# Reading of tokens: subtraction and sums moved to VectorE, another order of zero products and picking

**Trace summary.** The page is one execution under the profiler, slowest core; times in us unless marked ns, Lnnn a source line. Parts: engine busy times, 40 slices in busy tenths (PEclk is TensorE's granted clock), DMA queues, the critical chain, the costliest instruction groups (busy, mean ns, idle before and its releaser), DMA issues. The chain is left out here.

```text
span 1590.7 us, 32698 instructions
## 1 busy us (share of the span) xinstructions
PE 1451.4 (91%) x12350; PEld 938.1 (59%) x12350; DVE 1210.0 (76%) x2359; ACT 952.5 (60%) x2340; POOL 587.9 (37%) x612
## 2 busy tenths in 40 slices
PE   3699499999999999999878888699999799999997
PEld 2388267776766677777656666566665344444443
DVE  8898467777777777777715265369998899999996
ACT  7798378787888888787723143378885233233331
POOL 1000145544455555444500000037777533333332
PEclk9699689999999999999987899899999999999999
DMA  3033522333333332333262064457874344444443
GB/s 97 6 91 97 174 82 98 98 106 111 115 111 99 98 98 98 98 106 105 86 219 82 14 213 146 142 172 219 218 209 127 93 96 103 101 98 107 99 100 86
DMA packets 238093, 183.75 MB, mean 116 GB/s; under 512 B 168560, under 2 KB 169968, under 8 KB 237936
## 3 DMA queue, kind: packets, MB, share of 16 engines
q1 hardware_dynamic: 237936, 181.66, 39.8%
HBM read 94.37 MB, written 59.97 MB: 97 GB/s over the span
## 5 line engine op out<-in xcount | busy, mean ns | idle before, releaser
L1218 PE MATMUL al_ps<-w,al_xT 128*128 128x512 f32 (+2 forms) x1024 | 352.6, 498 | 0.0
L1218 PEld LDWEIGHTS al_ps<-w,al_xT 128*128 128x128 f32 x1024 | 193.1, 194 | 127.5 <-issue 107.3
L2376 POOL TENSOR_TENSOR ff_zq<-ff_z,ff_back 128x1024 bf16<-128x1024 fp8e4 x64 | 122.5, 1915 | 210.9 <-DVE ff_z L2400 210.9
L2342 ACT ACTIVATE ff_sg<-af_ps 128x1024 f32<-128x1024 f32 x64 | 65.5, 1024 | 148.8 <-PE af_ps L2425 148.8
L911 POOL TENSOR_TENSOR al_qv<-al_qv,al_qe 128x512 f32<-128x512 f32 x48 | 63.1, 1314 | 220.7 <-PE al_ps L1281 220.7
L2425 PE MATMUL af_ps<-wuT,xqT 128*128 128x512 bf16 x512 | 122.4, 382 | 6.8 <-DVE ff_z L2392 4.9
L2446 PE MATMUL af_ps<-wdT,ff_zT 128*128 128x512 bf16 x512 | 122.4, 382 | 5.6 <-DMA ff_zT<-ff_zq 5.6
L2425 PE MATMUL af_ps<-wgT,xqT 128*128 128x512 bf16 x512 | 121.9, 381 | 1.8 <-ACT ff_sg L2342 1.8
L2196 PE MATMUL af_ps<-ag_w,ag_aT 128*128 128x512 f32 x256 | 112.6, 593 | 1.7 <-ACT af_ps L2032 1.7
L896 POOL TENSOR_TENSOR al_qk<-al_r 128x512 f32<-128x512 f32 x64 | 82.4, 1288 | 69.3 <-DVE al_r L1093 69.0
L1045 ACT ACTIVATE al_p<-al_ps,al_mx 128x64 f32<-128x64 f32 x512 | 107.8, 355 | 0.0
(11 more groups left out here) (329 smaller groups left out, 3269.4 us busy)
## 6 DMA issues: line engine op xcount, KB each, us to landing
al_hx<-h_s SPq DMA_DIRECT2D x36, 256.0 KB, 2.7
o_s<-al_o SPq DMA_DIRECT2D x32, 272.0 KB, 2.2
h_s<-tk_w SPq DMA_DIRECT2D x16, 512.0 KB, 3.8
v_s<-al_v SPq DMA_DIRECT2D x32, 256.0 KB, 2.3
k_s<-al_kT SPq DMA_DIRECT2D x32, 256.0 KB, 2.4
q_s<-al_qT SPq DMA_DIRECT2D x32, 256.0 KB, 2.7
lt_k<-k_s SPq DMA_DIRECT2D x16, 512.0 KB, 4.9
lt_v<-v_s SPq DMA_DIRECT2D x16, 512.0 KB, 3.7
```

Of the source, the lines that this page charges most:

```text
L1218: ins = pe.matmul(out, xT[:, T, k], w[:, k, cols], start=False, stop=True, skip_group_check=True)
L2376: pool.tensor_tensor(zq[:, u].rearrange("p (k s) -> p k s", s=QB), z8[:, u].rearrange("p (k s) -> p k s", s=QB), back[:, u, :, None].to_br ...
```

**Timings so far.**

| what | us |
|---|---|
| median of 3 runs (lowest, highest) | 1593.46 (1586.12, 1595.72) |
| the profiled execution, its own time | 1592.48 |
| its span | 1590.7 |
| first and last instruction of the stage that is changed (zero operand, last picking) | 907.94, 986.05 |
| busy from 908 to 985: TensorE, VectorE, ScalarE | 63.25, 50.43, 32.82 |
| granted TensorE clock from 920 to 980, as a share | 1.00 |
| one exponential of 128x64, one read of its row sum (mean) | 0.312, 0.203 |
| one copy of the transposed weights, 64x256, on ScalarE (mean) | 0.378 |
| one normalising product, 128x256, on VectorE (mean) | 0.425 |

**Reference program.**

```
l2q = _split_heads(lmf @ w_l2t_q + b_l2t_q).reshape(B, H, Nb, M, DH)      # Nb = 4 blocks, M = 4 landmarks
ra = jax.nn.softmax(jnp.einsum('bhnmd,bhnsd->bhnms', l2q, kb) * scale, axis=-1)
ro = jnp.einsum('bhnms,bhnsd->bhnmd', ra, vb)
```

**Modification.** VectorE subtracts the maxima from the scores on the way from PSUM to the tile of weights, ScalarE takes one exponential over all 256 columns in place, and VectorE forms the row sums by a reduction ahead of the reciprocal. The next scores wait for the subtraction instead of the exponential. On VectorE, picking of the turn before comes right after normalising, then the next maximum and subtraction, then the queries of two turns ahead. On TensorE, all four zero products follow the next scores.

```diff
--- before.py
+++ after.py
@@ -1562,6 +1562,7 @@
         s_k, s_v = K.s_lt[0:2], K.s_lt[2:4]
         s_zero, s_ql, s_sc, s_max, s_exp, s_rec, s_norm, s_tr, s_copy, s_sum, s_lmx, s_pick, s_still = (sem(n) for n in (
             "zero", "ql", "sc", "max", "exp", "rec", "norm", "tr", "copy", "sums", "lmxr", "pick", "still"))
+        s_sub, s_tot = sem("sub"), sem("tot")
         block = ctx.enter_context(nc.Block())
 
         @block.sync
@@ -1585,13 +1586,8 @@
 
             def exp(i):
                 u = i % 2
-                act.wait_ge(s_max, i + 1)
-                if i >= 2:
-                    act.wait_ge(s_tr, i - 1)
-                for y in range(Y):
-                    ins = act.activation(pa[:, u, y], scores_b(u)[:, y * S:(y + 1) * S], ACT.Exp,
-                                         bias=nmax[:, u, y:y + 1], accum_out=tot[:, u, y:y + 1])
-                ins.then_inc(s_exp, 1)
+                act.wait_ge(s_sub, i + 1)
+                act.activation(pa[:, u], pa[:, u], ACT.Exp).then_inc(s_exp, 1)
 
             def copy(i):
                 u = i % 2
@@ -1625,12 +1621,19 @@
             def maximum(i):
                 u = i % 2
                 dve.wait_ge(s_sc, i + 1)
-                dve.tensor_reduce(nmax[:, u], scores_b(u)[:, 0:Y * S].rearrange("p (y s) -> p y s", s=S), AX.X,
-                                  ALU.max, negate=True).then_inc(s_max, 1)
+                x = scores_b(u)[:, 0:Y * S].rearrange("p (y s) -> p y s", s=S)
+                dve.tensor_reduce(nmax[:, u], x, AX.X, ALU.max, negate=True).then_inc(s_max, 1)
+                dve.wait_ge(s_max, i + 1)
+                if i >= 2:
+                    dve.wait_ge(s_tr, i - 1)
+                dve.tensor_tensor(pa[:, u], x, nmax[:, u, :, None].to_broadcast([P, Y, S]), ALU.add
+                                  ).then_inc(s_sub, 1)
 
             def norm(i):
                 u = i % 2
                 dve.wait_ge(s_exp, i + 1)
+                dve.tensor_reduce(tot[:, u], pa[:, u], AX.X, ALU.add).then_inc(s_tot, 1)
+                dve.wait_ge(s_tot, i + 1)
                 dve.reciprocal(tot[:, u], tot[:, u]).then_inc(s_rec, 1)
                 dve.wait_ge(s_rec, i + 1)
                 dve.tensor_tensor(pa[:, u], pa[:, u], tot[:, u, :, None].to_broadcast([P, Y, S]), ALU.mult
@@ -1655,12 +1658,12 @@
             maximum(0)
             for i in range(BATCH):
                 norm(i)
+                if i:
+                    pick(i - 1)
+                if i + 1 < BATCH:
+                    maximum(i + 1)
                 if i + 2 < BATCH:
                     queries(i + 2)
-                if i + 1 < BATCH:
-                    maximum(i + 1)
-                if i:
-                    pick(i - 1)
             pick(BATCH - 1)
 
         @block.tensor
@@ -1670,7 +1673,7 @@
                 pe.wait_ge(s_k[u], 16 * (i // 2 + 1))
                 pe.wait_ge(s_ql, i + 1)
                 if i >= 2:
-                    pe.wait_ge(s_exp, i - 1)
+                    pe.wait_ge(s_sub, i - 1)
                 for y in range(Y):
                     T, b = y // 2, y % 2
                     for k in range(KC):
@@ -1712,9 +1715,9 @@
             scores(0)
             for i in range(BATCH):
                 transposes(i)
-                stream()
                 if i + 1 < BATCH:
                     scores(i + 1)
+                stream()
                 stream()
                 sums(i)
 

```

**Forecast.** The prediction took a ring through VectorE and TensorE to bound a turn, at 4.24 us; a new turn of 4.13 us saves 0.11, about 1.7 us over 16 turns, giving 1592 us, range 1586 to 1597.

**After the run.** About level: a run takes 0.31% more time than it did.

| | before | after |
|---|---|---|
| median of 20 runs, us | 1591.93 | 1596.64 |
| ratio, 95% interval | | 1.0031 [1.0016, 1.0046] |
| span of the profiled execution, us | 1590.7 | 1603.7 |
| the changed stage in it, first zero operand to last picking, us | 78.1 | 90.0 |
| granted TensorE clock from 920 to 976 us | 1.00 | 0.79 |

The kernel became slower, by 0.31% (about 5 us). Two runs stand far off (4125.26 us of after, 2969.33 us among those of before that the experiments were compared with) and count in no ratio, and of the other 19 of after (1590.86 to 1605.53 us) the profiled one is the longest, so its stage shows the loss larger than the median has it.

The account below looks back on a forecast made before the run.

Parts of the forecast that it names:

- stay at about their cost: TensorE's waits for key loads: four turns, 2.6 us in all, longest 1.0, expected unchanged though keys are asked 0.5 us earlier.
- VectorE had slack where the scores now ask earlier: Scores right behind the transposes ask for keys 0.5 us earlier; VectorE was said to have some slack there.
- VectorE's sum of a turn: VectorE's new turn, sum through picking, maximum, subtraction and queries: 4.13 us against 4.24, 0.11 less a turn.
- The exponential over 256 columns: On ScalarE, the one exponential, an estimate of 0.4 us, fits under VectorE's queries of about 0.65 us.
- the 1.7 forecast for 16 turns: In the token-reading stage, 0.11 us saved a turn, about 1.7 us over 16 turns.
- The way to slower that the prediction named: Scores without products ahead wait 0.5 us for keys every turn; value products and loads slip: 1600 us, no separate chance given.

**Why the prediction was wrong.**

**What failed.** The forecast was 1.5 us faster, and the kernel became 0.31% slower [1.0016, 1.0046]. The time, 1596.64 us, lies just inside the range given (1586 to 1597), by the width of the range and not by its reasoning, as the direction was wrong. The step that failed was the expectation that the waits for keys would "stay at about their cost", because VectorE had slack where the scores now ask earlier. In the profiled executions they went from 2.6 us in all to 7.2, the longest from 1.0 to 2.3, and the longest brought a lower clock and slower turns behind them.

**The main cause of the outcome** is that the keys come too late for the new order. With nothing else altered than each load of keys issued ahead of the values of the turn before it, the same changed kernel took 1587.88 us, 0.9966 [0.9955, 0.9978] of before, instead of 1.0031; no wait for keys was left, and the granted clock was 1.00 from 920 to 976 us instead of 0.79. The same edit took the old kernel to 0.9969, so that with early keys nothing is left of the loss.

**Why they are late.** In the program as it was, keys are issued behind the values, whose issue waits for the value products. One issue of values and keys and the scores that use these keys, before (start us, us, engine, line, operation, idle before it; SPq issues the loads):

```profile
940.03 0.36 SPq L1575 DMA_DIRECT2D lt_v<-v_s  x1
...
940.44 0.47 SPq L1572 DMA_DIRECT2D lt_k<-k_s  x1
...
946.11 0.65 PE L1677 MATMUL lt_ps<-lt_k,lt_ql 128*32 128x64 f32 x32 [0.49 <-DMA lt_k<-k_s]
```

and after:

```profile
945.08 0.36 SPq L1576 DMA_DIRECT2D lt_v<-v_s  x1
...
945.48 0.47 SPq L1573 DMA_DIRECT2D lt_k<-k_s  x1
...
952.08 1.08 PE L1680 MATMUL lt_ps<-lt_k,lt_ql 128*32 128x64 f32 x32 [2.33 <-DMA lt_k<-k_s]
```

Without its wait TensorE would have begun these scores 5.2 us after the issue before, and 4.3 us after it in the changed kernel; in a turn there that went well it was 4.8. In the old kernel the loads that were waited for took 5.7 to 6.2 us until their scores began, in the changed one 5.7 to 6.6 at its four long waits: the loads were about as long in both kernels, and the time for them shrank. The wait that the prediction treats as a small leftover was the sign of a limit already reached, and the change spent the reserve in two ways at once: the scores ask earlier in the turn, and the turn is shorter.

**Why a wait costs more than its length.** The slack on VectorE was there, but the prediction weighed the wait against VectorE alone. TensorE idled 1.39 us for keys ahead of one group of scores, having idled 0.77 us for normalising shortly before; its granted clock fell from 1.00 to 0.50 in that wait, and the value products took 3.51 us instead of 1.89. Picking waited 2.61 us for them, and the next loads, which the value products release, went out late. That turn took 6.80 us from reciprocal to reciprocal. The Trainium skill, page "TensorE: Matmul & The Clock Gate", section "HAM oscillation — how this bites in real kernels", describes a wait for DMA between groups of matmuls that lets the array's clock fall so that the next group starts cold. The trace agrees, with waits shorter than in that page's example: scores at 1.08 us instead of 0.65 right behind the 1.39 us.

**Which part of the change brought it.** The move of the zero products. Alone, in the kernel before, with all four products behind the next scores, it made 1.0036 [1.0024, 1.0047]. The rest of the change, with the products back in their place, made 1.0006 [0.9994, 1.0019]. Even so the products are not a cure: with them back the clock still fell behind waits for keys of 1.1 and 1.5 us.

**What held.** VectorE's sum of a turn was 4.13 us by the prediction; the turns in which nothing held VectorE up took 4.08 us, and with early keys 4.09 in turn after turn, with no idle time between VectorE's operations. The exponential over 256 columns took 0.42 us (0.4 in the prediction, which worked it out from no row), and hides under the queries. But even this gain is small: with early keys in both kernels, the changed stage took 73.4 us and the old one 75.2, each in one profiled execution. These 1.8 us are about the 1.7 forecast for 16 turns, yet the whole times (0.9966 and 0.9969 of before) can't be told apart. So nearly all that the changed kernel with early keys gains over the kernel before, the old kernel gains from early keys alone.

**The other side.** The way to slower that the prediction named, scores without products ahead of them waiting for keys and the loads slipping with the value products, is what happened; it was priced at 8 us (0.5 us in each of 16 turns), and its 1600 us was left outside the range. It came as a few long waits with a half clock behind them, not as a small one in every turn.

**What to carry to other kernels.**

Ask of every load what its time is from issue to use, in the new order, and set it beside the longest landing seen, not beside the wait that the old order shows: waits in 4 turns of 16, of 1.0 us at the longest, said here that the reserve was used up. A load that is issued in order behind another inherits the other's wait; where its own buffer is free much earlier, it can be issued first: here that took the old kernel to 0.9969 of its time and the changed one from 1.0031 to 0.9966. Work without a result that stands ahead of a possible wait kept TensorE from idling through part of it here, so before such work is moved, see what it covers.

**What the runs showed of the hardware.**

The clock fell in or behind short waits, and the length of the wait alone doesn't settle here whether or when it falls. In the kernel after, waits for keys of 1.39, 1.51 and 2.33 us were followed by scores at 1.08 us, the duration at half clock; behind one of 1.42 us the scores still took 0.65 us, and only the products after them were slow (1.86 us instead of 1.04). By the mean granted clock of short stretches (an estimate), it fell 0.2 us into the wait of 1.39 us, 0.4 us into that of 1.51, 2.0 us into that of 2.33, and 0.65 us after that of 1.42 had ended. In the kernel before, a wait of 1.0 us with two products in front left the clock at 1.00; in the changed kernel with the products back in front, it fell behind waits of 1.1 and 1.5 us; and in the changed kernel with early keys 0.37 us of idle time a turn left it at 1.00. With the products moved alone, waits between 0.86 and 0.99 us were followed by either level. At the start of the stage, where TensorE idled 2.6 us ahead of the first transposes, it fell in every kernel here, the one before included.

By and large the time went with the clock over whole runs of the changed kernel: those of 1605.53 and 1605.35 us had a mean granted clock of 0.943, that of 1590.86 us 0.952, though one of 1592.03 us had 0.948. The spread of the runs did not follow the waits: it was 14.7 us in the changed kernel and 5.9 us with early keys (1584.35 to 1590.21), but only 3.0 us with the products moved alone (1596.24 to 1599.20), where TensorE waited longest for keys in all (8.0 us).
